# The FFN of the second last batch moved behind the last attention scores, the last batch's FFN tail given its own PSUM bank, and new instruction orders

### What is the reference?

```python
# 16 batches, 256 tokens, width 256, float32
def xattn(ctx, z, Wq, Wk, Wv, Wo):             # 16 heads of 64
    q, k, v = z @ Wq, ctx @ Wk, ctx @ Wv
    s = where(tril, q @ k.T / 8, -1e30)
    return concat(softmax(s) @ v) @ Wo
def ffn(y):
    idx = top_k(y @ w_router, 128)             # 128 of 256 rows of each batch
    xs = y[idx]
    q, k, v = (rmsnorm(xs, g1) @ W_qkv.T)      # 16 heads of 16
    u = xs + (causal_softmax(q @ k.T / 4) @ v) @ W_out.T
    h2 = rmsnorm(u, g2)
    u = u + (silu(h2 @ W1.T) * (h2 @ W2.T)) @ W3.T   # 682 wide
    return y with the rows idx replaced by u
x = x + tanh(g_xattn) * xattn(ctx, layernorm(x), ...)
x = x + tanh(g_ffn) * ffn(layernorm(x))
```

### What was edited?

Of batch 14 the steps from the row choice on (F2 to F6) come behind the last attention scores, its softmax transposes (F7) and value product (F8) behind the whole attention of batch 15, and its steps F10 to F14 between the steps F1 to F6 of batch 15. F15 of batch 14 comes behind F7 of batch 15. The FFN tail of batch 15 works in bkO in place of bkA. The `warm` groups are set anew: there are 156 such transposes where 164 stood after the start, and 7 where 6 stood ahead of the first projection. The lists of all engines for the start (batch 0) and for the repeated iteration are also in a new order. The diff is cut: the start's lists are left out, and all lists of ScalarE, GpSimd and VectorE, which follow the order of TensorE's. Where more of the FFN tail's steps read or write `tail_bank(b)` in place of bkA, one of them is shown.

```diff
         def g_bank(b, k):
-            return bkO if b == B - 1 and k == 1 else bkA
+            return bkO if b == B - 1 and k == 0 else bkA
+
+        def tail_bank(b):
+            return bkO if b == B - 1 else bkA
 
         def rank_bank(b):
             return bkO[:, :] if b == B - 1 else bkQK[:, :]
@@ -288,7 +291,8 @@
         def scored(eng, i, p):
-                eng.wait_ge(smk, i * 32 + 4 * p + 4)
+                last = 7 if i == B - 1 and p > 1 else p
+                eng.wait_ge(smk, i * 32 + 4 * last + 4)
 
         def center(eng):
...
-                elif p == 4 and b >= 1:
+                elif p == 4 and 1 <= b < B - 1:
                     eng.wait_ge(fxs, b)
                     eng.wait_ge(fptc, b)
-                elif p == 5 and b >= 1:
+                elif p == 5 and 1 <= b < B - 1:
                     eng.wait_ge(fqk_cp, 2 * b)
                     eng.wait_ge(fv_cp, 2 * b)
-                elif p >= 6 and b >= 1:
+                elif p >= 6 and 1 <= b < B - 1:
...
             def F8(b):
 
                 eng.wait_ge(fpf, b * 4 + 4)
-                need(eng, fot, 1, b, 0)
+                if b < B - 1:
+                    need(eng, fot, 1, b, 0)
                 for c in range(NC):
                     for ab in range(2):
                         for t in range(4):
-                            mm = eng.matmul(bkA[32 * t:32 * t + 32, c * P:(c + 1) * P], vfz[:, 8 * c + 2 * t + ab, :],
+                            mm = eng.matmul(tail_bank(b)[32 * t:32 * t + 32, c * P:(c + 1) * P], vfz[:, 8 * c + 2 * t + ab, :],
                                             pf[:, 2 * c + ab, t, :], start=(ab == 0), stop=(ab == 1))
                 mm.then_inc(fpo, 1)
 
...
-                product(bkA[:, 0:D], [(lambda a, c=c: hX[:, a, c, :], lambda a, c=c: woutX[:, a, c, :]) for c in range(NC)])\
+                product(tail_bank(b)[:, 0:D], [(lambda a, c=c: hX[:, a, c, :], lambda a, c=c: woutX[:, a, c, :]) for c in range(NC)])\
                     .then_inc(fup, 1)
...
                 if b == B - 1:
                     eng.wait_ge(fgl, b * 2 + 2 + k)
+                    if k == 1:
+                        eng.wait_ge(fot, B - 1)
                 elif k == 0:
                     eng.wait_ge(fgl, b * 2 + 2)
...
             for i in range(1, B - 1):
                 scores(i, 0)
                 scores(i, 1)
+                if i > 1:
+                    F8(i - 2)
                 pv(i - 1, 6)
                 pv(i - 1, 7)
-                if i > 1:
-                    F8(i - 2)
+                wo(i - 1, 1, 0)
                 proj(i, 2)
                 if i > 1:
                     F10(i - 2)
-                wo(i - 1, 1, 0)
                 wo(i - 1, 1, 1)
                 if i > 1:
                     F11(i - 2)
...
                 p_T0(i, 1)
                 v_proj(i, 1, 0)
                 p_T1(i, 0)
+                if i > 1:
+                    F13(i - 2, 0)
                 F1(i - 1)
-                if i > 1:
-                    F13(i - 2, 0)
                 scores(i, 2)
                 scores(i, 3)
                 pv(i, 0)
...
                 v_proj(i, 1, 1)
                 proj(i, 4)
+                F2(i - 1)
+                wo(i, 0, 0)
+                p_T0(i, 2)
+                F3(i - 1)
+                proj(i, 5)
+                p_T0(i, 3)
                 if i > 1:
                     F14(i - 2, 0)
-                F2(i - 1)
-                p_T0(i, 2)
-                if i > 1:
                     F14(i - 2, 1)
-                proj(i, 5)
-                F3(i - 1)
-                wo(i, 0, 0)
-                p_T0(i, 3)
                 F4(i - 1)
                 p_T1(i, 1)
                 scores(i, 4)
...
                 if i > 1:
                     F15(i - 2)
                 prep_Tc(i + 1)
+                F7(i - 1, 1)
                 scores(i, 7)
                 proj(i + 1, 0)
-                F7(i - 1, 1)
+                v_proj(i + 1, 0, 0)
                 F7(i - 1, 2)
-                v_proj(i + 1, 0, 0)
                 p_T0(i, 6)
                 proj(i + 1, 1)
                 p_T0(i, 7)
...
             pv(B - 2, 6)
             pv(B - 2, 7)
+            proj(B - 1, 2)
             F10(B - 3)
-            proj(B - 1, 2)
             wo(B - 2, 1, 0)
-            F11(B - 3)
             wo(B - 2, 1, 1)
             p_T0(B - 1, 0)
+            F11(B - 3)
+            proj(B - 1, 3)
+            p_T0(B - 1, 1)
             F12(B - 3, 0)
-            proj(B - 1, 3)
+            p_T1(B - 1, 0)
             F12(B - 3, 1)
+            F1(B - 2)
             v_proj(B - 1, 1, 0)
-            F1(B - 2)
-            p_T0(B - 1, 1)
-            F13(B - 3, 0)
-            v_proj(B - 1, 1, 1)
-            p_T1(B - 1, 0)
+            pv(B - 1, 0)
+            pv(B - 1, 1)
             scores(B - 1, 2)
             scores(B - 1, 3)
-            pv(B - 1, 0)
-            pv(B - 1, 1)
+            F13(B - 3, 0)
+            proj(B - 1, 4)
+            v_proj(B - 1, 1, 1)
+            proj(B - 1, 5)
+            p_T0(B - 1, 2)
+            wo(B - 1, 0, 0)
+            p_T0(B - 1, 3)
             F13(B - 3, 1)
-            F2(B - 2)
-            proj(B - 1, 4)
-            F14(B - 3, 0)
-            F3(B - 2)
-            F14(B - 3, 1)
-            p_T0(B - 1, 2)
-            F4(B - 2)
-            p_T0(B - 1, 3)
-            proj(B - 1, 5)
             p_T1(B - 1, 1)
             scores(B - 1, 4)
             scores(B - 1, 5)
             pv(B - 1, 2)
-            F5(B - 2)
             pv(B - 1, 3)
-            F6(B - 2)
             proj(B - 1, 6)
+            F14(B - 3, 0)
             p_T0(B - 1, 4)
-            wo(B - 1, 0, 0)
+            proj(B - 1, 7)
+            F14(B - 3, 1)
             p_T0(B - 1, 5)
-            proj(B - 1, 7)
+            wo(B - 1, 0, 1)
             p_T1(B - 1, 2)
             scores(B - 1, 6)
             scores(B - 1, 7)
-            wo(B - 1, 0, 1)
-            F7(B - 2, 0)
             pv(B - 1, 4)
             pv(B - 1, 5)
-            F7(B - 2, 1)
+            warm(2, 128, 'F2 14')
+            F2(B - 2)
             F15(B - 3)
-            warm(7, 128, 'p_T0 15 6')
+            F3(B - 2)
+            warm(9, 128, 'F4 14')
+            F4(B - 2)
             p_T0(B - 1, 6)
-            F7(B - 2, 2)
-            warm(2, 128, 'p_T0 15 7')
+            warm(3, 128, 'F5 14')
+            F5(B - 2)
             p_T0(B - 1, 7)
-            F7(B - 2, 3)
+            warm(2, 128, 'F6 14')
+            F6(B - 2)
             p_T1(B - 1, 3)
-            F8(B - 2)
+            warm(9, 128, 'pv 15 6')
             pv(B - 1, 6)
             pv(B - 1, 7)
+            wo(B - 1, 1, 0)
+            wo(B - 1, 1, 1)
+            F7(B - 2, 0)
+            F7(B - 2, 1)
+            F7(B - 2, 2)
+            warm(8, 128, 'F7 14 3')
+            F7(B - 2, 3)
+            warm(6, 128, 'F8 14')
+            F8(B - 2)
+            F1(B - 1)
+            warm(5, 128, 'F10 14')
             F10(B - 2)
-            wo(B - 1, 1, 0)
+            warm(5, 128, 'F11 14')
             F11(B - 2)
-            wo(B - 1, 1, 1)
+            warm(9, 128, 'F12 14 0')
             F12(B - 2, 0)
+            warm(3, 128, 'F2 15')
+            F2(B - 1)
+            warm(2, 128, 'F3 15')
+            F3(B - 1)
             F12(B - 2, 1)
-            warm(13, 128, 'F1 15')
-            F1(B - 1)
-            warm(6, 128, 'F13 14 0')
+            F4(B - 1)
             F13(B - 2, 0)
-            warm(17, 128, 'F2 15')
-            F2(B - 1)
+            warm(3, 128, 'F5 15')
+            F5(B - 1)
+            warm(2, 128, 'F13 14 1')
             F13(B - 2, 1)
-            warm(7, 128, 'F3 15')
-            F3(B - 1)
+            F6(B - 1)
+            warm(32, 128, 'F14 14 0')
             F14(B - 2, 0)
-            F4(B - 1)
             F14(B - 2, 1)
-            F5(B - 1)
-            warm(9, 128, 'F6 15')
-            F6(B - 1)
-            F15(B - 2)
-            warm(26, 128, 'F7 15 0')
             F7(B - 1, 0)
-            warm(8, 128, 'F7 15 1')
             F7(B - 1, 1)
-            warm(8, 128, 'F7 15 2')
             F7(B - 1, 2)
             warm(8, 128, 'F7 15 3')
             F7(B - 1, 3)
-            warm(6, 128, 'F8 15')
+            F15(B - 2)
+            warm(1, 128, 'F8 15')
             F8(B - 1)
             warm(8, 128, 'F10 15')
...
             A3 = rows_hi(hX, x_bank, fp3, fh_hi)
-            A9 = rows_hi(hX, lambda b: bkA, fpo, fo_hi)
-            A11 = rows_hi(h2X, lambda b: bkA, fp11, fh2_hi)
+            A9 = rows_hi(hX, tail_bank, fpo, fo_hi)
+            A11 = rows_hi(h2X, tail_bank, fp11, fh2_hi)
...
             def V1(b):
 
                 eng.wait_ge(fp1, b + 1)
+                if b == B - 1:
+                    eng.wait_ge(fm2, b)
                 if b == 0:
...
             V3 = rows_lo(hX, x_bank, fh_hi, fh_lo)
-            V9 = rows_lo(hX, lambda b: bkA, fo_hi, fo_lo)
-            V11 = rows_lo(h2X, lambda b: bkA, fh2_hi, fh2_lo)
...
```

(281 more changed lines are left out.)

87 lines of the change are left out of this document (33 added, 54 removed).

### Where does the old version spend its time?

The page is one execution under the profiler, slowest core; times in us unless marked ns, Lnnn a source line. Parts: engine busy times, 40 slices in busy tenths (PEclk is TensorE's granted clock), DMA queues, the critical chain, the costliest instruction groups (busy, mean ns, idle before and its releaser), DMA issues.

```text
span 986.1 us, 24107 instructions
## 1 busy us (share of the span) xinstructions
PE 970.0 (98%) x8599; PEld 867.8 (88%) x8599; DVE 672.3 (68%) x2825; ACT 636.4 (65%) x2179; POOL 419.5 (43%) x766
## 2 busy tenths in 40 slices
PE   7999999999999999999999999999999999999998
PEld 6778898998989898898899889889988989988897
DVE  5866677666777666767766677666677776667663
ACT  5666757567585666848466675756757576585743
POOL 3415445343453544345344344534435444443421
PEclk9999999999999999999999999999999999999999
DMA  8220100101010010101001010010101001000000
GB/s 230 101 62 1 34 1 2 44 2 44 2 44 1 2 45 1 45 1 33 13 2 45 1 45 1 6 40 1 45 1 44 2 1 44 1 23 1 13 1 23
DMA packets 34886, 25.80 MB, mean 26 GB/s; under 512 B 14588, under 2 KB 34512, under 8 KB 34768
## 3 DMA queue, kind: packets, MB, share of 16 engines
q1 hardware_dynamic: 34768, 24.26, 8.2%
HBM read 20.06 MB, written 4.19 MB: 25 GB/s over the span
## 4 chain that ended last, share of the span: by engine, by line
PE 93%; DVE 3%; ACT 2%; POOL 1%; issue 1%; DMA 0%; POOLq 0%; ACTq 0%; DVEq 0%
PE bkQK L514 18%; PE bkW L514 18%; PE bkS L602 10%; PE bkS L514 9%; PE bkO L639 6%; PE bkA L514 4%; PE bkS L751 3%; PE bkO L616 3%; PE bkO L626 3%; PE bkO L617 3%; PE bkO L641 3%; PE bkS L742 2%; PE bkQK L525 2%; PE bkA L761 2%; PE bkS L728 2%; PE bkA L796 1%
## 5 line engine op out<-in xcount | busy, mean ns | idle before, releaser
L427 POOL TENSOR_SCALAR pm<-pm,ri 128x256 f32<-128x256 f32 (+1 forms) x512 | 211.2, 431 | 369.8 <-DVE ri L1441 368.3
L1110 ACT ACTIVATE pm<-pm,mn 128x256 f32<-128x256 f32 (+1 forms) x512 | 225.7, 444 | 53.5 <-DVE mn L1436 53.5
L1436 DVE CUSTOM_DVE_ANT_0 pm<-bkS,mask 128x256 f32<-128x256 f32 (+1 forms) x512 | 149.4, 352 | 15.7 <-PE bkS L602 15.7
L514 PE MATMUL bkQK<-zX,wqX 128*128 128x256 f32 x768 | 120.9, 293 | 0.8 <-DVE zX L1403 0.8
L1086 ACT ACTIVATE p0F<-bkO 128x512 f32<-128x512 f32 x128 | 75.8, 592 | 64.4 <-PE bkO L617 64.4
L602 PE MATMUL bkS<-qkF 64*128 64x256 f32 (+1 forms) x1024 | 111.9, 344 | 1.8 <-DVE qkF L1425 0.8
L514 PE MATMUL bkQK<-cX,wkX 128*128 128x256 f32 x768 | 112.7, 283 | 0.0
L602 PEld LDWEIGHTS bkS<-qkF 64*128 64x128 f32 x1024 | 88.8, 186 | 23.2 <-issue 16.6
L514 PEld LDWEIGHTS bkQK<-zX,wqX 128*128 128x128 f32 x768 | 100.3, 189 | 7.3 <-issue 2.8
L514 PE MATMUL bkW<-wvX,cX 128*128 128x512 f32 x384 | 104.4, 407 | 0.1
L514 PE MATMUL bkW<-woX,oX 128*128 128x256 f32 x768 | 101.7, 285 | 0.0
(11 more groups left out here) (194 smaller groups left out, 1905.7 us busy)
## 6 DMA issues: line engine op xcount, KB each, us to landing
xin<-in_x SPq DMA_DIRECT2D x16, 256.0 KB, 3.0
cin<-in_ctx SPq DMA_DIRECT2D x16, 256.0 KB, 3.5
x<-in_x SPq DMA_DIRECT2D x16, 256.0 KB, 3.7
out<-stage SPq DMA_DIRECT2D x16, 256.0 KB, 2.2
stage<-in_L_ffn_W SPq DMA_DIRECT2D x2, 640.0 KB
raw<-in_L_xattn_Wv SPq DMA_DIRECT2D x4, 256.0 KB, 4.1
raw<-in_L_xattn_Wo SPq DMA_DIRECT2D x4, 256.0 KB, 5.3
stage<-in_L_ffn_W_qkv SPq DMA_DIRECT2D x1, 768.0 KB, 5.7
```

The source lines that it names most:

```text
L427: eng.tensor_scalar(blk[:, o:o + w], blk[:, o:o + w], ri[:, p % 2, j:j + 1], 1.0, ALU.mult, ALU.mult).then_inc(nm, 1)
L514: mm = eng.matmul(dst, lhs(a), rhs(c), start=(start and k == 0), stop=(stop and k == n - 1))
L1110: eng.activation(blk[:, o:o + w], blk[:, o:o + w], ACT.Exp, bias=mn[:, p % 2, j:j + 1], scale=-1.0, accum_out=sm[:, p % 2, j:j + 1]).then_ ...
L1436: eng.tensor_tensor_reduce(blk[:, o:o + w], src, mask[:, 2 * P - w:2 * P], 1.0, 3e38, ALU.add, ALU.min, mn[:, p % 2, j:j + 1]).then_inc(sm ...
```

### What were the times without the change?

| what | value |
|---|---|
| measured time, median of 3 | 987.89 us |
| profiled execution, its own time | 987.83 us |
| span of the profile | 986.1 us |
| PE busy | 970.0 us (98%), 8599 matmuls |
| DVE / ACT / POOL busy | 672.3 / 636.4 / 419.5 us |
| granted TensorE clock | 1.0 in nearly all of the span |
| chain that ended last, PE's part | 93% |

### What did the forecast say?

The prediction took TensorE to bound the kernel almost everywhere. Its terms, -0.9 (filler) + 0.4 (new waits) - 0.7 (start) - 0.5 (repeated iterations), gave -1.7 us, so 986.2 us, between 983.2 and 989.4 us.

### Faster or slower?

About level: a run takes 0.27% less time than it did.

The changed kernel takes 985.47 us (median of 12 runs, 985.16 to 986.56); the kernel before, run beside it, 988.38 us (median of 12, 987.88 to 988.54). The ratio is 0.9973, with a 95% interval of 0.9966 to 0.9981: 2.9 us less.

A forecast was written before the change was run, and what follows sets the result against it.

The forecast's parts named there:

- the forecast side: Whole kernel: faster than before, forecast as 1.7 us less; chance of faster by over 0.2% put at 0.43.
- the term for the repeated iterations: Repeated iterations: the new order wins back 0.5 us of TensorE's 2.8 us of idle time.
- the one for the start: Start: the new order of the first batch wins back an estimated 0.7 us of TensorE's idle time.
- a new order that opens a wait of 0.2 us on a softmax result: Repeated iterations: 14 such waits cost 2.8 us, kernel takes 989.8 us; chance of slower by over 0.2% 0.17.
- 8 fewer filler transposes: End: filler falls from 164 to 156 at about 0.11 us each, giving back 0.9 us.
- new waits: End: merging two chains behind F1 of batch 15 costs small waits, 0.4 us lost.
- One reading of the change: End: batch 14's F2 to F6 move to where the last batch's FFN waits for VectorE, ScalarE and GpSimd, replacing filler.

### Why was the prediction right in sum and wrong in its terms?

The main cause of the gain is one hidden wait in the repeated iteration, met 14 times: with the new repeated iterations alone the kernel took 984.02 us against 988.01 us, 4.0 us less, of which the new start took 1.6 us back. TensorE's scores of pair 5 need a bank that ScalarE must first copy out; the copy is scaled by an inverse norm from GpSimd, and in the kernel before GpSimd computed that norm behind 2.3 us of other work. The norm was there 0.5 us too late for the copy, and TensorE stood for 0.3 us (0.20 us of it as a gap in its weight loads). The old kernel with nothing but those two GpSimd steps swapped took 983.50 us against 988.01, 4.5 us less; the pair of scores behind the product shrank from 1.82 to 1.51 us. The change has this swap too, and its other new lists, which put the row choice earlier, also bring the norm in time: with the swap alone taken back out of it, it took 985.74 us, no slower beyond the noise. So in it either of the two is enough.

The prediction said 986.2 us, 1.7 us less; 985.47 us is within its range and on the forecast side. That the sum came out near is luck: the term for the repeated iterations was too small and the one for the start had the wrong sign, and the two errors (3.5 us too little gain, 2.3 us too much) ran against each other.

- The repeated iterations were to gain little, 0.5 us, since TensorE showed only 2.8 us of idle time there. This step failed. They gave 4.0 us, more than all that idle time. The row of busy time counted each matmul with a modelled end: a 128-column one lasts 0.27 us in the rows but follows the one before by 0.11 us. Short waits vanish under such ends, and the 14 of 0.3 us did. The trace had them in another place: the weight loads of the scores idled 16.6 us in 92 places for "issue" before, 13.1 us in 78 places after, and 13.5 us in 78 places in the old kernel with the swap alone. The Trainium skill says in "Perfetto Trace Analysis", under "Identifying the Most-Contended Engine", that matmul busy time is no good measure of how near TensorE is to its limit, since its instructions are pipelined, and that the share of peak FLOP/s and the busy time of the weight loads are to be looked at instead. The trace agrees: in the middle TensorE's matmuls were busy 869.59 of 872.40 us, its weight loads only 781.20 us. On one point it differs: the Trainium skill has pipelined matmuls look smaller in the trace, and in these rows, with modelled ends, they look longer than the slot they take.
- For a slower kernel the prediction named a new order that opens a wait of 0.2 us on a softmax result in each of the 14 iterations, 2.8 us. A wait of that kind and size was what mattered, but it hung on the inverse norm, and it was in the old kernel and went.
- The start was to win back 0.7 us of its idle time. This step failed too, in its sign: the new start alone costs 1.6 us (989.61 against 988.01). The first scores, and so the first softmax, come 1.85 us later behind the second projection (13.40 against 11.55 us), and that move alone, made in the old start, costs 1.1 us in its shorter runs. The idle time of the first 60 us did not tell of it: 4.9 + 4.6 = 9.4 us before, 3.8 + 5.8 = 9.6 us after. Idle time in a stretch says that something else sets its length; it does not say that another order shortens it.
- The end was to give 0.9 us for 8 fewer filler transposes and to lose 0.4 us in new waits, 0.5 us in all. No run speaks against it: the new end alone took 987.97 us against 988.01, an interval of 1.1 us less to 0.6 us more, and in the traces the stretch from batch 15's context transposes to its end is 0.3 us shorter with the new end. The two parts of the sum were not measured apart. One reading of the change was off: F2 to F6 of batch 14 were not moved into the waits of the last FFN but among the softmax transposes of batch 15; what went into those waits were F10 to F12. The batch 15 rank step did start 2.6 us earlier relative to its batch, but F10 to F12 now stand behind it in place of ahead of it, and 2.3 us of that lead are gone by the last softmax transposes.

So the change's headline, the moved FFN of batch 14, carries 0.3 us of the gain at most. Putting the norm early in the old kernel gives 1.6 times the gain of everything together (4.5 against 2.9 us), chiefly because the new start's 1.6 us are not paid.

What stays open: which of the start's steps makes up the part beyond the first scores, and whether the row choice set earlier would free the norm by itself.

### What carries over to other kernels?

When an engine is busy in every slice, don't take its idle time as the most that an order can win: compare the distance between two steps with the distance between the same steps elsewhere (a pair of scores took 1.50 us in one place and 1.82 us in another), and look at the idle time of the weight loads. The same comparison points at one more place: in the iteration that begins near 525 us the first two pairs of scores take 1.70 us in the kernel before (527.30 to 529.00 us), in the changed kernel (526.95 to 528.65) and with the swap alone (525.13 to 526.83); no run here shows why. For each semaphore that guards a reused bank, follow the copy that frees it to its last input; a small step on a side engine, here 0.56 us behind 2.3 us of work that could come later, can hold the bottleneck engine once in every iteration. Measure the parts of a large reorder one by one, since a gain and a loss may be bundled.

### What did the runs show of the hardware?

In the start the granted clock can fall for some us, and not in every run of the same kernel. With the first scores behind the second projection, at 13.52 us where they start at 11.55 us in the kernel before, four of ten runs took 991.2 to 991.3 us and six 989.35 to 989.55 us; the long ones have a mean granted clock of 0.998 over the whole run, the short ones 0.999 or 1.0. In a long one's profile the clock was 1.00 up to 25 us and then 0.55, 0.50, 0.50 and 0.74 in the next four us, which are its two levels, 2.4 and 1.2 GHz, and mixes of them. In the 3 us before it fell TensorE was busy 1.39 us. In the kernel before it was busy 1.87 us from 21 to 24 us, and in a profile of the new start alone 1.66 us of the same three, and there the clock stayed at 1.00. That the idle time is what brought the clock down is not shown, since no short run of that kernel was profiled. Other kernels with the new start had such runs too: two of eleven with the new start alone (990.78 and 990.92 us at 0.998), one of the changed kernel's twelve (986.56 us at 0.998), and two of eleven of the changed kernel with the swap taken back (987.12 and 987.19 us at 0.998). None of the five runs of the kernel with the swap alone did so.
